# A four-layer graph network on one core: waits and instructions of both convolutions and of the weighting in another order

## The chip, the cores and the metric

One NeuronCore of a Trainium2 chip. The metric is device time in microseconds, the median of several runs of the whole kernel. Engines are named as in the profile: PE (TensorE), PEld (its weight loads), DVE (VectorE), ACT (ScalarE), POOL (GpSimd), SP (the queue that issues most transfers).

## The reference

100,000 nodes of 64 numbers and 50,000 edges, sorted by target. Four graph layers each add to `x` a function of `relu(layernorm(x))`. The change touches layer 0, two graph convolutions one after the other, and the last step of layer 1, in which messages are weighted by attention and summed:

```python
def gcn_conv(x, src, dst, W, b, n_nodes):
    deg = segment_sum(ones, dst); dinv = where(deg > 0, rsqrt(max(deg, 1)), 0)
    norm = dinv[src] * dinv[dst]
    return segment_sum((x @ W)[src] * norm[:, None], dst) + b

x = x + gcn_conv(relu(gcn_conv(h, W1, b1)), W2, b2)         # layer 0
out = segment_sum(msg * mean_attn[:, None], dst) + bias      # layer 1
x = x + relu(layernorm(out))
```

## The kernel before, in words

The 50,000 edges are laid out as 128 partitions of 392 consecutive edges and taken in 49 chunks of T = 8 columns. Every stage is a block in which each engine runs its own loop over the chunks, two buffers per tile, and the engines meet by semaphores alone. `ready(engine, sems, c)` waits until chunk c has been made; `free(engine, sems, c)` waits until the user of the same buffer, chunk c-2, is done. There is no scheduler: an engine's instructions run in the order in which its function writes them, and `leading`, `each_chunk`, `streamed` and `skewed` say how the parts of neighbouring chunks are interleaved. `leading(first, second)` writes `first(c+1)`, then `second(c)`; `each_chunk` writes one part for each chunk; `skewed` writes `front(c+1)`, `middle(c)`, `back(c+1)`, `finish(c-1)`; `streamed` writes `loads(c)`, `early(c-1)`, `late(c-4)`.

`convolution(True)` (tiles `ca_...`) is the first convolution. POOL gathers the source rows of a chunk in eight indirect transfers into `g` (392 in the stage). DVE's `front` copies the columns for index and `dinv`, then makes `off` (L1423), which marks nodes without edges and must wait until ACT's `kept` of two chunks before has been made, and only then copies `x` (L1425) and centres it. `middle` finishes the normalised rows `h_next` of the chunk before, for layer 1; `back` makes variance and `h`; `finish` sums along the eight columns (`sum_along`, L1508). PE's `turn_rows` first adds the gathered rows into `o_ps` and then transposes `h`; `product` multiplies by W1. ACT's `norm` squares `x`, takes the root and squares `u`; `product` copies `ht`, `m`, makes `kept` in eight scaled pieces (L1351), and takes the root for `u`.

`convolution(False)` (tiles `cb_...`) is the second. Its `front` scales the gathered sums, adds the bias and makes `h` (L1437). PE transposes `h` of chunk c+1, then, for chunk c, multiplies by W2 (L1391) and puts the node rows `nx` and a constant row into `o_ps` (L1400, L352). ACT's `product` copies `ht`, copies `m` (L1343), copies `ny` from `o_ps` (L1358), and then does `next_norm` for chunk c-2: the squares `usq` (L1043) and the root `usd` (L1051) of the layer norm that layer 1 needs. DVE's `middle` reduces these squares to `uvar` (L1047), and `finish` applies the root to the chunk before the last, sums along, multiplies by `dinv` of the target (L1490), adds the bias and the residual, and centres the result into `u`.

`weighted()` (tiles `w_...`) is DVE's and ACT's work on stored messages: SP loads a chunk's messages `m` and base rows, stores the raw sums `s` in `early`, and stores the finished rows `full` in `late`, four chunks after their load. `middle` on DVE writes `full` (L2067) and waits until the store of two chunks before has landed.

`carry(...)` follows each summing stage and joins sums that cross a partition's end; for the second convolution it scales what it carries by `dinv` of the target.

Of the kernel before, what the change touches and what calls it, by code (L numbers as in the profile page):

```python
# [25 lines left out]
D = 64  # L26
REL = 8
RULES = 4
T = 8
# [22 lines left out]
def at(i, k):  # L52
    return Chunk(i + k // 2, k % 2)
# [17 lines left out]
def ready(eng, sems, c, each=1):  # L71

    hold(eng, sems[c.k], (c.half + 1) * each)
# [152 lines left out]
def build(nc, A, out):  # L226
# [33 lines left out]
    with top:  # L260
# [949 lines left out]
        def convolution(first):  # L1210
# [3 lines left out]
            with ctx:  # L1214
# [105 lines left out]
                @block.scalar  # L1320
                def _(act):
                    def norm(c):
                        if first:
                            squares(act, x[c.k][:, :, :], sq[c.k][:, :, :], centred, squared, c)
                            deviation(act, var[c.k][:, :], sd[c.k][:, :], summed, rooted, c)
                            squares(act, u[c.k][:, :, :], usq[c.k][:, :, :], ucentred, usquared, c)

                    def next_root(c):
                        deviation(act, uvar[c.k][:, :], usd[c.k][:, :], usummed, urooted, c)

                    def next_norm(c):
                        squares(act, u[c.k][:, :, :], usq[c.k][:, :, :], ucentred, usquared, c)
                        next_root(c)

                    def product(c):

                        ready(act, h_turned, c)
                        free(act, m_made, c)
                        nc.scalar.activation(ht[c.k][:, :], t_ps[c.k][:, :], ACT.Copy).then_inc(ht_ready[c.k], 1)

                        ready(act, m_made, c)
                        free(act, s_ready, c)
                        nc.scalar.activation(m[c.k][:, :, :], m_ps[c.k][:, :].rearrange("p (t d) -> p t d", d=D),  # L1343
                                             ACT.Copy).then_inc(m_ready[c.k], 1)
                        if first:

                            ready(act, o_made, c)
                            ready(act, off_ready, c)
                            free(act, kept_out, c, 16)
                            for t in range(T):  # L1350
                                last = nc.scalar.activation(kept[c.k][:, t, :], o_ps[c.k][:, t * D:(t + 1) * D],  # L1351
                                                            ACT.Copy, scale=off[c.k][:, t:t + 1])
                            last.then_inc(kept_ready[c.k], 1)
                            next_root(c)
                        else:
                            ready(act, n_made, c)
                            free(act, ny_out, c, 16)
                            nc.scalar.activation(ny[c.k][:, :, :], o_ps[c.k][:, :].rearrange("p (t d) -> p t d", d=D),  # L1358
                                                 ACT.Copy).then_inc(ny_ready[c.k], 1)
                            if not (isinstance(c.half, int) and c.half == 0):  # L1360
                                next_norm(at(c.half - 1, c.k))
                    leading(act, CH, norm, product)
                    if not first:
                        next_norm(at(CH // 2 - 1, 1))
                        next_norm(at(CH // 2, 0))

                @block.tensor
                def _(pe):
                    def turn_rows(c):
                        if first:  # L1370

                            ready(pe, gathered, c, 16 * T)
                            free(pe, kept_ready, c)
                            nc.tensor.matmul(o_ps[c.k][:, :].rearrange("p (t d) -> p t d", d=D), ident[:, :],
                                             g[c.k][:, :, 0:D], start=True, stop=False, skip_group_check=True)
                            last = add_row(o_ps[c.k][:, :], ADD_INACTIVE_X2)
                            last.then_inc(o_made[c.k], 1)
                        ready(pe, h_ready, c)
                        free(pe, ht_ready, c)
                        for j in range(T // 2):  # L1380
                            last = nc.tensor.transpose(t_ps[c.k][:, j * P:(j + 1) * P],  # L1381
                                                       h[c.k][:, 2 * j:2 * j + 2, :].rearrange("p t d -> p (t d)"),
                                                       ident[:, :])
                        last.then_inc(h_turned[c.k], 1)

                    def product(c):

                        ready(pe, ht_ready, c)
                        free(pe, m_ready, c)
                        for j in range(T // 2):  # L1390
                            last = nc.tensor.matmul(m_ps[c.k][:, j * P:(j + 1) * P], ht[c.k][:, j * P:(j + 1) * P],  # L1391
                                                    wblock[:, W1_L0 if first else W2_L0, :], start=True, stop=True)
                        last.then_inc(m_made[c.k], 1)
                        if not first:

                            ready(pe, nx_in, c, 16)
                            free(pe, ny_ready, c)
                            for half in range(2):
                                part = slice(half * T * D, (half + 1) * T * D)
                                nc.tensor.matmul(o_ps[c.k][:, part], ident[:, :], nx[c.k][:, part],  # L1400
                                                 start=True, stop=False, skip_group_check=True)
                                last = add_row(o_ps[c.k][:, part], ADD_INACTIVE)
                            last.then_inc(n_made[c.k], 1)
                    leading(pe, CH, turn_rows, product)

                @block.vector
                def _(dve):
# [5 lines left out]
                    def front(c):  # L1413
                        ready(dve, gathered, c, 16 * T)
                        if first:
# [3 lines left out]
                            st.mark(dve.tensor_copy(cur[c.k][:, DINV_SRC, :], g[c.k][:, :, D + 1]))  # L1419
                            st.mark(dve.tensor_copy(slots[:, bass.ds(c.index, 1), DINV_SRC, :].rearrange("p o t -> p (o t)"),  # L1420
                                                    g[c.k][:, :, D + 1]))
                            free(dve, kept_ready, c)
                            dve.tensor_scalar(off[c.k][:, :], g[c.k][:, :, D + 1], 0.0, None,  # L1423
                                              ALU.is_equal).then_inc(off_ready[c.k], 1)
                            st.link(dve.tensor_copy(x[c.k][:, :, :], g[c.k][:, :, 0:D]))  # L1425
                            dve.sem_inc(used[c.k], 1)
                            centre(dve, st, x[c.k][:, :, :], mean[c.k][:, :], T, centred, c)
                        else:
                            st.link(dve.tensor_copy(cur[c.k][:, :, :],
                                                    slots[:, bass.ds(c.index, 1), :, :].rearrange("p o s t -> p (o s) t")))  # L1430
                            d = bc(cur[c.k][:, DINV_SRC, :], T)
# [44 lines left out]
                    def finish(c):  # L1476
# [10 lines left out]
                        sum_along(dve, st, s, m[c.k], fcur[:, SAME_PREV, :], c)  # L1487
                        if not first:

                            st.link(dve.tensor_tensor(y[c.k][:, :, :], s[c.k][:, :, :], bc(fcur[:, DINV_DST, :], T),  # L1490
                                                      ALU.mult))
                            st.link(dve.tensor_tensor(y[c.k][:, :, :], y[c.k][:, :, :], rb(B2_L0, T), ALU.add))
                            ready(dve, xd_in, c, 16)
                            st.link(dve.tensor_tensor(y[c.k][:, :, :], y[c.k][:, :, :], target[c.k][:, :, :], ALU.add))
                        dve.sem_inc(s_ready[c.k], 1)
# [20 lines left out]
        def carry(tag, raw, table=None, more=None, stats=False, base=None):  # L1516
# [3 lines left out]
            with ctx:  # L1520
# [53 lines left out]
                def _(dve):  # L1574
# [4 lines left out]
                    clear_turn(dve, st)  # L1579
                    carry_sum(dve, st, turner, tail[:, :], carried[:, :])  # L1580
                    dve.wait_ge(got, 32 if base is not None else 16)
                    if more == "scaled":

                        st.link(dve.scalar_tensor_tensor(lead[:, :], carried[:, :], slots[:, 0, DINV_DST, 0:1],
                                                         lead[:, :], ALU.mult, ALU.add))
                    else:
                        st.link(dve.tensor_tensor(lead[:, :], lead[:, :], carried[:, :], ALU.add))
                    if more is not None:
                        x, mu, sd, inv = work[:, 0:D], work[:, 2 * D + 2:2 * D + 3], work[:, 2 * D + 1:2 * D + 2], work[:, 2 * D + 3:2 * D + 4]
                        if more == "layer1":  # L1590
# [389 lines left out]
        def weighted():  # L1980
            ctx = ExitStack()
            with ctx:
# [22 lines left out]
                def _(sp):  # L2005
# [4 lines left out]
                    def early(c):  # L2010
                        ready(sp, s_ready, c)
                        sp.dma_start(edge_cols(rows(raw1), c), s[c.k][:, :, :]).then_inc(s_out[c.k], 16)
                        free(sp, y_ready, c)
                        sp.dma_start(base[c.k][:, :, :], edge_cols(rows(x1d), c)).then_inc(base_in[c.k], 16)

                    def late(c):
                        ready(sp, y_ready, c)
                        sp.dma_start(edge_cols(rows(x2), c), full[c.k][:, :, :]).then_inc(y_out[c.k], 16)
                    streamed(sp, CH, loads, early, late)
                    for k in range(2):  # L2020
                        n = CH // 2 + (1 - k)
                        sp.wait_ge(s_out[k], 16 * n)
# [924 lines left out]
```

## Time and profile before

| What | Value |
|---|---|
| Median of 3 runs | 6634.92 us (6623.7 to 6676.22) |
| Profiled execution | 6672.99 us, its span 6671.3 us |
| Busy share of the span | DVE 71%, PE 55%, POOL 48%, PEld 44%, ACT 30% |
| First convolution | gathers from 912.7 us, the last sums at 1499.4 us |
| Second convolution | gathers from 1513.0 us, the last copy at 2524.6 us |
| Weighting | loads from 3380.8 us, the last store at 3898.7 us |

Times in the profile are microseconds from the span's start; the profile comes from one execution, by the hardware profiler. "Idle before" is time in which an engine did nothing ahead of an instruction, and behind the arrow stands what ended it. Releasers are inferred from semaphore events. Busy shares mix a dozen stages with different limits, so a change in one stage is read from that stage's own rows.

### The profile page before, as it was taken

The numbers are of one execution on the slowest core, as the hardware profiler recorded it, in microseconds if no ns is written. First come the engines' busy times: TensorE is split into PE (matmuls) and PEld (weight loads), VectorE is DVE, ScalarE is ACT, GpSimd is POOL, SyncE is SP. The second block draws the span as 40 slices with busy tenths as digits, with TensorE's granted clock in tenths as the row PEclk, the third lists the DMA queues.
The fourth block names the chain that finished last, engine by engine and source line by source line (L and its number), as shares of the span: only waits on it lengthen the run. The fifth ranks groups of instructions, "written<-read, shape, count | busy, mean of one in ns | idle before, by whom it ended". The sixth has DMA issues, their size and how long they took to land. (4 is left out here: it accounts for less than half of the span.)

```text
span 6671.3 us, 83190 instructions
## 1 busy us (share of the span) xinstructions
PE 3701.0 (55%) x20524; PEld 2961.9 (44%) x20547; DVE 4719.6 (71%) x10001; ACT 1974.2 (30%) x4181; POOL 3187.8 (48%) x3171
## 2 busy tenths in 40 slices
PE   6425545543333345999800038888688985444443
PEld 3212222221111115999800037777488985444442
DVE  9868867774444445777777758888567776888886
ACT  0013323331111112444322223333233332444443
POOL 7424456655333324555200034444255554777776
PEclk8656655555555556888755559999777777666665
DMA  1136633324333333434223346666499995343342
GB/s 54 31 104 188 187 103 94 89 91 98 101 101 105 102 99 74 94 87 91 54 74 99 98 92 123 125 125 126 94 222 253 248 248 140 108 108 108 109 108 72
DMA packets 518233, 771.74 MB, mean 116 GB/s; under 512 B 191131, under 2 KB 210053, under 8 KB 518150
## 3 DMA queue, kind: packets, MB, share of 16 engines
q1 hardware_dynamic: 412430, 670.05, 29.6%
q0 software_dynamic: 101024, 99.79, 15.8%
q10 hardware_dynamic: 4696, 1.07, 0.1%
q14 instruction: 65, 0.53, 0.0%
q8 instruction: 18, 0.29, 0.0%
HBM read 426.51 MB, written 348.28 MB: 116 GB/s over the span
## 5 line engine op out<-in xcount | busy, mean ns | idle before, releaser
L811 POOL DMA_INDIRECT cb_g<-sum0a,last_i x392 | 389.8, 994 | 549.4 <-DVEq L1433 440.3
L811 POOL DMA_INDIRECT ra_g<-x,last_i x392 | 374.8, 956 | 422.2 <-DVEq L2367 312.4
L811 POOL DMA_INDIRECT rb_g<-sum2a,last_i x392 | 408.1, 1041 | 310.9 <-DVEq L2367 179.3
L811 POOL DMA_INDIRECT a_g<-h,last_i x392 | 385.9, 984 | 317.5 <-DVEq L1834 207.4
L1875 PE MATMUL rb_m_ps<-wrel,rb_by_rel 128*128 128x64 f32 x3136 | 486.3, 333 | 68.5 <-DVEq L2384 68.5
L1875 PEld LDWEIGHTS rb_m_ps<-wrel,rb_by_rel 128*128 128x128 f32 x3136 | 480.8, 248 | 75.5 <-DVEq L2384 75.5
L811 POOL DMA_INDIRECT ca_g<-x_info,src_i x392 | 389.4, 993 | 203.2 <-issue 115.0
L822 POOL DMA_INDIRECT out<-a_y,out_i x392 | 401.6, 1025 | 138.5 <-issue 118.6
L811 POOL DMA_INDIRECT a_g<-sum2b,last_i x392 | 395.3, 1008 | 119.5 <-issue 119.5
L1875 PE MATMUL a_m_ps<-wrel,a_by_rel 128*128 128x64 f32 x3136 | 418.6, 302 | 0.0
L1875 PEld LDWEIGHTS a_m_ps<-wrel,a_by_rel 128*128 128x128 f32 x3136 | 413.0, 218 | 0.0
L1381 PE MATMUL cb_t_ps<-ident,cb_h 128*128 128x128 f32 x196 | 54.6, 434 | 617.6 <-DVE cb_h L1437 617.6
L1875 PE MATMUL ra_m_ps<-wrel,ra_by_rel 128*128 128x64 f32 x3136 | 368.6, 280 | 0.0
L1875 PEld LDWEIGHTS ra_m_ps<-wrel,ra_by_rel 128*128 128x128 f32 x3136 | 367.2, 198 | 0.0
L2678 PE MATMUL a_t_ps<-ident,a_h 128*128 128x128 f32 x392 | 96.5, 427 | 478.0 <-DVEq L2786 478.0
L811 POOL DMA_INDIRECT nf_got<-in_x,idx_j x196 | 223.9, 1142 | 275.8 <-DMA xd<-nf_got 190.8
L1047 DVE TENSOR_REDUCE cb_uvar<-cb_usq 128x8 f32<-128x512 f32 x49 | 33.6, 686 | 428.9 <-ACT cb_usq L1043 428.9
L1381 PEld LDWEIGHTS cb_t_ps<-ident,cb_h 128*128 128x128 f32 x196 | 35.0, 217 | 644.7 <-DVE cb_h L1437 644.7
L1164 PE MATMUL nf_z_ps<-nf_ht,wblock 128*128 128x512 f32 x196 | 182.7, 1086 | 235.1 <-ACT nf_ht L1141 235.1
L816 POOL DMA_INDIRECT lead<-raw,lead_idx x1 | 1.0, 1006 | 652.3 <-DVE c_extra L1578 652.3
L1869 DVE SCALAR_TENSOR_TENSOR rb_by_rel<-rb_types,relid,rb_hst 128x1024 f32<-128x1024 bf16 x196 | 240.7, 1289 | 95.8 <-ACT rb_hst L2247 67.5
L389 PE MATMUL c_t_ps<-ident,turn 128*128 128x128 f32 x2 | 1.0, 476 | 550.8 <-DVEq L379 550.8
(622 smaller groups left out, 10956.5 us busy)
## 6 DMA issues: line engine op xcount, KB each, us to landing
x_info<-nf_x SPq DMA_DIRECT2D x48, 528.0 KB, 2.7
z_nodes<-nf_z SPq DMA_DIRECT2D x49, 512.0 KB, 3.0
rb_nz<-z_nodes SPq DMA_DIRECT2D x49, 512.0 KB, 13.2
nf_x<-in_x SPq DMA_DIRECT2D x48, 512.0 KB
cb_nx<-in_x SPq DMA_DIRECT2D x48, 512.0 KB
x_kept<-cb_ny SPq DMA_DIRECT2D x48, 512.0 KB, 3.7
rb_nx<-x_kept SPq DMA_DIRECT2D x48, 512.0 KB, 9.5
out<-rb_ny SPq DMA_DIRECT2D x48, 512.0 KB, 7.6
```

What stands on the lines that cost most here:

```text
L389: nc.tensor.transpose(result[:, 0:P], turn[:, :], ident[:, :]).then_inc(turned, 1)
L811: return pool.indirect_dma_start(out=tile, out_offset=None, in_=dram_t, in_offset=bass.IndirectOffsetOnAxis(ap=idx, axis=0))
L816: return pool.indirect_dma_start(out=tile, out_offset=None, in_=dram_t, in_offset=bass.IndirectOffsetOnAxis(ap=idx, axis=0), bounds_check= ...
L822: return pool.indirect_dma_start(out=dram_t, out_offset=bass.IndirectOffsetOnAxis(ap=idx, axis=0), in_=tile, in_offset=None, bounds_check= ...
L1047: dve.reduce_sum(var, sq, AX.X).then_inc(summed[c.k], 1)
L1164: last = nc.tensor.matmul(z_ps[c.k][:, j * 512:(j + 1) * 512], wblock[:, ROOT1, :], ht[c.k][:, j * 512:(j + 1) * 512], start=True, stop=True)
L1381: last = nc.tensor.transpose(t_ps[c.k][:, j * P:(j + 1) * P], h[c.k][:, 2 * j:2 * j + 2, :].rearrange("p t d -> p (t d)"), ident[:, :])
L1869: st.mark(dve.scalar_tensor_tensor(by_rel[:, rr, :], types[:, :], relid[:, rr:rr + 1], turned[:, :], ALU.is_equal, ALU.mult))
L1875: last = nc.tensor.matmul(m_ps[:, t * D:(t + 1) * D], by_rel[:, rr, t * P:(t + 1) * P], wrel[:, which, rr, :], start=(rr == 0), stop=(rr = ...
L2678: last = nc.tensor.transpose(t_ps[:, t * P:(t + 1) * P], h[c.k][:, t, :, :].rearrange("p a d -> p (a d)"), ident[:, :])
```

## The change

Six edits, in three stages:

- second convolution, PE: `turn_rows` and `product` of one chunk are written in one piece (`both`, by `each_chunk`);
- second convolution, ACT: `next_norm` of chunk c-2 stands between `ht` and `m` instead of behind `ny`; and `m` is copied in eight pieces, each scaled by `dinv` of the target. DVE's product by it and the scaled addition of `carry` go; DVE waits for `m` of chunk c-2 before it overwrites `cur`, which the pieces read;
- first convolution, DVE: `off` is made from `cur` behind the centring, so its wait for `kept` moves there;
- first convolution, ACT: the squares of `u` move from `norm` to the end of `product` of the chunk before;
- weighting, SP: the store of `full` moves from `late` into `early` of the next chunk.

```diff
                     def product(c):
...
+                        if not first and not (isinstance(c.half, int) and c.half == 0):
+                            next_norm(at(c.half - 1, c.k))
                         ready(act, m_made, c)
                         free(act, s_ready, c)
...
+                            for t in range(T):
+                                last = nc.scalar.activation(m[c.k][:, t, :], m_ps[c.k][:, t * D:(t + 1) * D], ACT.Copy,
+                                                            scale=cur[c.k][:, DINV_DST, t:t + 1])
+                            last.then_inc(m_ready[c.k], 1)
...
                             next_root(c)
+                            if not (isinstance(c.index, int) and c.index == CH - 1):
+                                next_squares(at(c.half, c.k + 1))
...
-                            if not (isinstance(c.half, int) and c.half == 0):
-                                next_norm(at(c.half - 1, c.k))
...
+                    def both(c):
+                        turn_rows(c)
+                        product(c)
+                    if first:
+                        leading(pe, CH, turn_rows, product)
+                    else:
+                        each_chunk(pe, CH, both)
...
                             centre(dve, st, x[c.k][:, :, :], mean[c.k][:, :], T, centred, c)
+                            free(dve, kept_ready, c)
+                            dve.tensor_scalar(off[c.k][:, :], cur[c.k][:, DINV_SRC, :], 0.0, None,
+                                              ALU.is_equal).then_inc(off_ready[c.k], 1)
                         else:
+                            free(dve, m_ready, c)
...
-                            st.link(dve.tensor_tensor(y[c.k][:, :, :], s[c.k][:, :, :], bc(fcur[:, DINV_DST, :], T),
-                                                      ALU.mult))
...
                     def early(c):
...
                         sp.dma_start(base[c.k][:, :, :], edge_cols(rows(x1d), c)).then_inc(base_in[c.k], 16)
+                        if not (isinstance(c.index, int) and c.index == 0):
+                            store(prev(c))
...
-                    streamed(sp, CH, loads, early, late)
+                    streamed(sp, CH, loads, early, lambda c: None)
+                    store(at(CH // 2, 0))
```

PE at the start of the second convolution, before (the digit behind a tile is its buffer, so 0 is an even chunk; `cb_t_ps` are transposes, `cb_m_ps` the product, `cb_o_ps` the node rows):

```order
L1381 MATMUL cb_t_ps0<-ident,cb_h0 128x128 x4
L1381 MATMUL cb_t_ps1<-ident,cb_h1 128x128 x4
L1391 MATMUL cb_m_ps0<-wblock,cb_ht0 128x128 x4
L1400 MATMUL cb_o_ps0<-cb_nx0,ident 128x512
L352 MATMUL cb_o_ps0<-row_parts,ones 128x512 x3
L1400 MATMUL cb_o_ps0<-cb_nx0,ident 128x512
L352 MATMUL cb_o_ps0<-row_parts,ones 128x512 x3
L1381 MATMUL cb_t_ps0<-ident,cb_h0 128x128 x4
L1391 MATMUL cb_m_ps1<-wblock,cb_ht1 128x128 x4
```

The same place after the change:

```order
L1393 MATMUL cb_t_ps0<-ident,cb_h0 128x128 x4
L1403 MATMUL cb_m_ps0<-wblock,cb_ht0 128x128 x4
L1412 MATMUL cb_o_ps0<-cb_nx0,ident 128x512
L352 MATMUL cb_o_ps0<-row_parts,ones 128x512 x3
L1412 MATMUL cb_o_ps0<-cb_nx0,ident 128x512
L352 MATMUL cb_o_ps0<-row_parts,ones 128x512 x3
L1393 MATMUL cb_t_ps1<-ident,cb_h1 128x128 x4
L1403 MATMUL cb_m_ps1<-wblock,cb_ht1 128x128 x4
```

The transposes of the next chunk have moved behind the product and the node rows of the chunk before.

ACT in the loop of the second convolution, the second of two chunks, before:

```order
L1339 ACTIVATE cb_ht<-cb_t_ps 128x512
L1343 ACTIVATE cb_m<-cb_m_ps 128x512
L1358 ACTIVATE cb_ny<-cb_o_ps 128x1024
L1043 ACTIVATE cb_usq<-cb_u 128x512
L1051 ACTIVATE cb_usd<-cb_uvar,eps 128x8
```

And after:

```order
L1343 ACTIVATE cb_ht<-cb_t_ps 128x512
L1043 ACTIVATE cb_usq<-cb_u 128x512
L1051 ACTIVATE cb_usd<-cb_uvar,eps 128x8
L1354 ACTIVATE cb_m<-cb_m_ps,cb_cur 128x64 x8
L1372 ACTIVATE cb_ny<-cb_o_ps 128x1024
```

Squares and root have moved ahead of the copy of `m`, and that copy is eight instructions that read `cur`.

DVE in the first convolution, the `front` of a chunk and the first instruction of `middle`, before:

```order
L1418 COPY last_i<-ca_g 128x8
L1419 COPY ca_cur<-ca_g 128x8
L1420 COPY slots<-ca_g 128x8
L1423 TENSOR_SCALAR ca_off<-ca_g 128x8
L1425 COPY ca_x<-ca_g 128x512
L1669 TENSOR_REDUCE ca_mean<-ca_x 128x8
L1670 SCALAR_TENSOR_TENSOR ca_x<-ca_mean,ca_x 128x512
L1443 RECIPROCAL ca_umean<-ca_usd 128x8
```

And after:

```order
L1437 COPY last_i<-ca_g 128x8
L1438 COPY ca_cur<-ca_g 128x8
L1439 COPY slots<-ca_g 128x8
L1441 COPY ca_x<-ca_g 128x512
L1682 TENSOR_REDUCE ca_mean<-ca_x 128x8
L1683 SCALAR_TENSOR_TENSOR ca_x<-ca_mean,ca_x 128x512
L1445 TENSOR_SCALAR ca_off<-ca_cur 128x8
L1463 RECIPROCAL ca_umean<-ca_usd 128x8
```

`ca_off`, which waits for ACT, has moved behind three instructions that don't.

## Rows read from the trace of the kernel before

**Rows 1.** The page: its span, GB/s in 40 slices, and the chain that ended last by engine.

```profile
span 6671.3 us, 83190 instructions
...
GB/s 54 31 104 188 187 103 94 89 91 98 101 101 105 102 99 74 94 87 91 54 74 99 98 92 123 125 125 126 94 222 253 248 248 140 108 108 108 109 108 72
...
DVE 0%; issue 0%; PE 0%; POOL 0%; DVEq 0%; ACT 0%; POOLq 0%
```

**Rows 2.** Three stretches: busy PE, PEld, DVE, ACT, POOL; granted clock, DMA share, GB/s.

```profile
924.30:1480.50 556.20, 283.39 (x808) 153.34 (x808) 399.37 (x1177) 211.60 (x661) 380.51 (x383) 0.54 0.30 88
1577.00:2478.00 901.00, 329.07 (x968) 164.40 (x968) 426.49 (x925) 131.14 (x220) 342.15 (x344) 0.58 0.37 102
3405.00:3857.00 452.00, 0.00 (x0) 0.00 (x0) 348.20 (x776) 126.76 (x430) 0.00 (x0) 0.50 0.31 100
```

**Rows 3.** Waits in the second convolution: total us, times, longest us.

```profile
DVE cb_uvar L1047 <- ACT cb_usq L1043: 404.2, 44, 11.1
```

**Rows 4.** Order of time, second convolution, one pass: start us, us, engine, line, operation [idle before].

```profile
2008.96 0.69 DVE L1437 SCALAR_TENSOR_TENSOR cb_h<-cb_x,cb_cur 128x512 f32<-128x512 f32 x1
...
2009.70 1.12 PE L1381 MATMUL cb_t_ps<-ident,cb_h 128*128 128x128 f32 x4 [12.92 <-DVE cb_h L1437]
...
2012.57 0.60 ACT L1343 ACTIVATE cb_m<-cb_m_ps 128x512 f32<-128x512 f32 x1 [12.41 <-PE cb_m_ps L1391]
...
2017.29 1.02 ACT L1358 ACTIVATE cb_ny<-cb_o_ps 128x1024 f32<-128x1024 f32 x1 [4.12 <-PE cb_o_ps L352]
...
2018.21 0.62 ACT L1043 ACTIVATE cb_usq<-cb_u 128x512 f32<-128x512 f32 x1
2018.86 0.69 DVE L1047 TENSOR_REDUCE cb_uvar<-cb_usq 128x8 f32<-128x512 f32 x1 [9.21 <-ACT cb_usq L1043]
2019.58 0.30 ACT L1051 ACTIVATE cb_usd<-cb_uvar,eps 128x8 f32<-128x8 f32 x1 [0.75 <-DVE cb_uvar L1047]
...
2027.73 0.19 DVE L1429 COPY cb_cur<-slots 128x64 f32 x1
...
2028.97 1.34 POOL L811 DMA_INDIRECT cb_g<-sum0a,last_i  x1 [10.48 <-DVEq L1433]
```

**Rows 5.** Second convolution by line: busy us, mean ns, idle before.

```profile
L1490 DVE TENSOR_TENSOR cb_y<-cb_s,cb_fcur 128x512 f32<-128x512 f32 x49 | 33.9, 692 | 1.7
...
L1047 DVE TENSOR_REDUCE cb_uvar<-cb_usq 128x8 f32<-128x512 f32 x49 | 33.6, 686 | 428.9 <-ACT cb_usq L1043 428.9
```

**Rows 6.** Order of time, the opening of the second convolution.

```profile
1538.75 1.91 PE L1391 MATMUL cb_m_ps<-wblock,cb_ht 128*128 128x128 f32 x8
...
1548.11 0.59 ACT L1339 ACTIVATE cb_ht<-cb_t_ps 128x512 f32<-128x512 f32 x1
```

**Rows 7.** GpSimd's gathers by line (first convolution, opening of the second), and `cb_g` min/median/max ns.

```profile
L811 POOL DMA_INDIRECT ca_g<-x_info,src_i x383 | 380.9, 994 | 165.5 <-issue 112.6 <-PE ca_o_ps L352 52.9
...
L811 POOL DMA_INDIRECT cb_g<-sum0a,last_i x24 | 24.0, 1001 | 7.3 <-issue 7.3
...
L811 POOL DMA_INDIRECT cb_g<-sum0a,last_i x392: 941/947/1464, 1513.0 to 2448.2; - x196
```

**Rows 8.** Order of time, first convolution, one pass.

```profile
1200.88 0.17 DVE L1423 TENSOR_SCALAR ca_off<-ca_g 128x8 f32<-128x8 f32 x1 [1.71 <-ACT ca_kept L1351]
...
1202.26 0.69 DVE L1670 SCALAR_TENSOR_TENSOR ca_x<-ca_mean,ca_x 128x512 f32<-128x512 f32 x1
...
1206.59 0.73 DVE L1473 SCALAR_TENSOR_TENSOR ca_h<-ca_x,ca_mean 128x512 f32<-128x512 f32 x1
...
1210.72 1.74 ACT L1351 ACTIVATE ca_kept<-ca_o_ps,ca_off 128x64 f32<-128x64 f32 x8
...
1212.50 0.17 DVE L1423 TENSOR_SCALAR ca_off<-ca_g 128x8 f32<-128x8 f32 x1 [1.17 <-ACT ca_kept L1351]
```

**Rows 9.** The weighting by line.

```profile
L2067 DVE SCALAR_TENSOR_TENSOR w_full<-w_y,w_base 128x512 f32<-128x512 f32 x49 | 33.9, 693 | 43.6 <-DMA x<-w_full 43.5
```

**Rows 10.** Transfers issued in the second convolution: count, KB each, median us to landing.

```profile
x_kept<-cb_ny SPq DMA_DIRECT2D x45, 512.0 KB, 3.7
```

More of the change, by code:

```diff
@@ L1325, in norm, with next_squares @@
                             deviation(act, var[c.k][:, :], sd[c.k][:, :], summed, rooted, c)
-                            squares(act, u[c.k][:, :, :], usq[c.k][:, :, :], ucentred, usquared, c)
+                            if isinstance(c.index, int) and c.index == 0:
+                                next_squares(c)
+                    def next_squares(c):
+                        squares(act, u[c.k][:, :, :], usq[c.k][:, :, :], ucentred, usquared, c)
                     def next_root(c):
@@ L1331, in next_norm @@
                     def next_norm(c):
-                        squares(act, u[c.k][:, :, :], usq[c.k][:, :, :], ucentred, usquared, c)
+                        next_squares(c)
                         next_root(c)
@@ L1339, in product @@
                         nc.scalar.activation(ht[c.k][:, :], t_ps[c.k][:, :], ACT.Copy).then_inc(ht_ready[c.k], 1)
+                        if not first and not (isinstance(c.half, int) and c.half == 0):
+                            next_norm(at(c.half - 1, c.k))
                         ready(act, m_made, c)
                         free(act, s_ready, c)
-                        nc.scalar.activation(m[c.k][:, :, :], m_ps[c.k][:, :].rearrange("p (t d) -> p t d", d=D),
-                                             ACT.Copy).then_inc(m_ready[c.k], 1)
+                        if first:
+                            nc.scalar.activation(m[c.k][:, :, :], m_ps[c.k][:, :].rearrange("p (t d) -> p t d", d=D),
+                                                 ACT.Copy).then_inc(m_ready[c.k], 1)
+                        else:
[3 more added lines that the diff above has]
+                            last.then_inc(m_ready[c.k], 1)
                         if first:
@@ L1403, in product @@
                             last.then_inc(n_made[c.k], 1)
-                    leading(pe, CH, turn_rows, product)
+                    def both(c):
+                        turn_rows(c)
+                        product(c)
+                    if first:
+                        leading(pe, CH, turn_rows, product)
+                    else:
+                        each_chunk(pe, CH, both)
                 @block.vector
@@ L1421, in front @@
                                                     g[c.k][:, :, D + 1]))
-                            free(dve, kept_ready, c)
-                            dve.tensor_scalar(off[c.k][:, :], g[c.k][:, :, D + 1], 0.0, None,
-                                              ALU.is_equal).then_inc(off_ready[c.k], 1)
                             st.link(dve.tensor_copy(x[c.k][:, :, :], g[c.k][:, :, 0:D]))
@@ L1488, in finish @@
                         if not first:
-                            st.link(dve.tensor_tensor(y[c.k][:, :, :], s[c.k][:, :, :], bc(fcur[:, DINV_DST, :], T),
-                                                      ALU.mult))
-                            st.link(dve.tensor_tensor(y[c.k][:, :, :], y[c.k][:, :, :], rb(B2_L0, T), ALU.add))
+                            st.link(dve.tensor_tensor(y[c.k][:, :, :], s[c.k][:, :, :], rb(B2_L0, T), ALU.add))
                             ready(dve, xd_in, c, 16)
@@ L1581, in _ @@
                     dve.wait_ge(got, 32 if base is not None else 16)
[L1582 to L1587, printed above, removed]
+                    st.link(dve.tensor_tensor(lead[:, :], lead[:, :], carried[:, :], ALU.add))
                     if more is not None:
@@ L2014, in early, with store @@
                         sp.dma_start(base[c.k][:, :, :], edge_cols(rows(x1d), c)).then_inc(base_in[c.k], 16)
-                    def late(c):
+                        if not (isinstance(c.index, int) and c.index == 0):
+                            store(prev(c))
+                    def store(c):
                         ready(sp, y_ready, c)
                         sp.dma_start(edge_cols(rows(x2), c), full[c.k][:, :, :]).then_inc(y_out[c.k], 16)
-                    streamed(sp, CH, loads, early, late)
+                    streamed(sp, CH, loads, early, lambda c: None)
+                    store(at(CH // 2, 0))
                     for k in range(2):
```

## The prediction

> **What bounds the kernel now.** I read the page first. Its chain of what ended last is no help: every engine has 0% of the span there, as the chain stops inside the last small stage [rows 1]. So I went by stage, with a table of busy time in three stretches: 48 passes of the first convolution take 556.20 us with VectorE busy for 399.37; 44 passes of the second take 901.00, and VectorE is busy for 426.49 of them; 44 passes of the weighting take 452.00, VectorE busy for 348.20 [rows 2]. The two convolutions do nearly the same amount of VectorE work per chunk, yet the first needs 556.2 / 48 = 11.59 us per chunk and the second 901 / 44 = 20.48. No engine fills the second one. That is a chain of waits, and the next view asks which.
>
> In the second convolution VectorE waits 404.2 us, 44 times, for ScalarE's squares `cb_usq`, that is 9.19 us per pass [rows 3]. The order of time shows why. VectorE ends `cb_h` of chunk c+1 at about 2009.65; only then does TensorE transpose it and, queued behind, multiply chunk c. ScalarE copies that product at 2012.57, after 12.41 us without work, must wait for the node matmuls until it writes `cb_ny` at 2017.29, then makes the squares of chunk c-2 at 2018.21, and VectorE, which has done nothing since 2009.65, goes on at 2018.86 [rows 4]. The inputs of those squares lay ready since VectorE's last pass. So the ring runs VectorE, TensorE, ScalarE, VectorE once per chunk, with nothing beside it.
>
> **The second convolution after.** The change cuts this ring in two places. TensorE does transpose, product and node matmuls of one chunk in one piece, so the product of chunk c no longer stands behind the transposes of chunk c+1. And ScalarE makes the squares and root of chunk c-2 ahead of the copy of `cb_m` instead of after `cb_ny`. The squares then need only VectorE's centred `cb_u`, one pass old; they run while VectorE is in the next front part. The 9.19 us go.
>
> VectorE also loses one instruction: the product with DINV_DST, x49 at 692 ns [rows 5], moves to ScalarE, which now copies `cb_m` in eight scaled pieces. Such pieces are in the trace: the eight of `ca_kept` take 1.74 us [rows 8], against 0.60 for the single copy at 2012.57 [rows 4]: 1.14 us more of ScalarE per chunk, off VectorE's path.
>
> What is late next? VectorE alone: 20.48 - 9.19 - 0.69 = 10.60 us per pass, wait for `cb_usd` included. The others must fit beneath:
> - The TensorE and ScalarE ring. TensorE now waits for `cb_ht` in the middle of its piece, and behind it stand the node matmuls and the next transposes; `cb_ht` stands behind `cb_ny` of the chunk before. In the stage's opening, product start to the end of the next `cb_ht` is 1538.75 to 1548.70, so 9.95 us [rows 6]. It fits, with 0.65 us to spare. The granted clock's mean in the later stretch is 0.58 of full speed [rows 2], so most of that work runs near the lower of the two levels (1.2 GHz) as it is, and should not get longer.
> - The scaled copy of chunk c waits for the root of chunk c-2, so for VectorE's `cb_uvar`. By VectorE's end of `cb_h`, that is 0.69 for `cb_uvar`, 0.30 for the root [rows 4], 1.74 for the pieces: done some 2.9 us after. The new wait of VectorE's front part (`cb_cur` may be overwritten only when the pieces of the chunk before the last are made) has the whole front queued behind it, but that part starts 2027.73 - 2018.86 - 0.69 = 8.2 us after [rows 4]: 5 us of cover.
> - GpSimd's gathers: eight of 1001 ns plus 7.3 / 24 = 0.30 us of issue are 10.4 us per chunk in the dense opening [rows 7]. This fits by 0.2 only, so I take a pace of 10.65 to 10.75.
> - The transfers: 102 GB/s at a share of 0.37 [rows 2] become some 195 at 0.7; the page has slices of 248 to 253 GB/s [rows 1]. SP issues the store of `cb_ny` behind that of `cb_y`, some 7 us after the end of a `cb_h`, and ScalarE needs the buffer 2.9 us after the next such end: by this estimate it has 6 us to land, and takes 3.7 [rows 10].
>
> Sum: all idle time ahead of `cb_uvar` is 428.9 us [rows 5], of which I leave 2 to the passes behind the loop; the instruction is 33.9; 427 + 34 = 461, less some 6 for a gather that comes late now and then: **455 us**. The bounds: 462 if the gathers never hold, 413 at the pace of the first rival below.
>
> **The first convolution.** One pass is 1212.50 - 1200.88 = 11.62 us from one `ca_off` to the next, and each waits for ScalarE's `ca_kept` [rows 8]. The ring is `ca_h` (ends 1207.32), transposes, product of the chunk before, copy, `ca_kept` (ends 1212.46), `ca_off`, and then the copy, mean and centring of the next chunk ahead of its `ca_h`. The change puts `ca_off` behind the centring, reading the copy of the column in `ca_cur`. The copy, mean and centring, from 1201.05 to 1202.95 and so 1.9 us [rows 8], then run while `ca_kept` is still being made. The ring falls to 11.6 - 1.9 = 9.7 us. The squares of `u` leave their place ahead of `ca_ht` and go behind the root of `ca_u`: what waits for them, `ca_uvar`, comes a pass later, behind `ca_off` and `ca_h_next`, so this costs nothing; and where they stood they lay beside TensorE's transposes, so it gains nothing.
>
> What is late next is GpSimd: 383 gathers took 380.9 us busy and 165.5 idle, of which 52.9 waited for TensorE to have read the buffer [rows 7]. Without waits they need 383 x (0.994 + 0.304) = 497 us, not 546.4: **49 us** gained. At best 67, if each gather took the median 947 ns of the second convolution [rows 7]; 25 if only a quarter of the 1.9 us comes off the ring (a pace of 11.1). Below nothing it cannot go, as nothing joins this ring.
>
> **The weighting.** `w_full` waits 43.6 us for its own store of two chunks before [rows 9], since SP issues that store only after the sums three chunks on. Now SP issues it in the pass after, as soon as it is made; it lands long before. SP's new wait has the load `w_m` of the next chunk but one behind it; that load then starts one middle part later than now and still has a whole pass (452.00 / 44 - 0.9 = 9.4 us) before it is used. **42 us**; 30 if the load is late at times, 44 at best. The carry stage trades a scaled addition for a plain one, once: nothing.
>
> **Sum.** 455 + 49 + 42 = 546 us. The profiled execution took 6672.99, so 6127; it lies 38 us above the median 6634.92, and as the waits that go hang on instruction times and order, I take the same 546 from the median: **6089 us**.
>
> **The rivals.**
> The forecast's order of events holds, but the ring of TensorE and ScalarE becomes the bound: the pieces of `cb_m` don't lie beside the node matmuls but add their 1.74 to the 9.95, a pace of 11.7. Then the second convolution gives 44 x 8.8 + 26 (the passes outside the table's stretch) = 413, and the time is 6635 - 413 - 91 = 6131. For it: only 0.65 us of slack at the lower clock. Against: the copy starts once `cb_uvar` is out, while the node matmuls run. Chance 0.09.
>
> The ring does not open: some wait I missed still makes the squares follow `cb_ny`. Then the pace is 20.48 - 0.69 + 1.14 = 20.9, which costs 20, and the two other stages give 91: 6564. Against: no such wait stands in the code. Chance 0.03.
>
> GpSimd is held up by a VectorE that is busy for (426.49 - 30) / 44 = 9.0 of 10.65 us, 0.85 (it is 0.47 in the second convolution's stretch now, [rows 2]). The gathers' median is 947 ns and the longest 1464 [rows 7]; the one that meets VectorE's front part at 2028.97 takes 1.34 us [rows 4]. If all eight took 1.34, the pace would be 8 x 1.64 = 13.1, the second convolution would give 44 x 7.4 + 26 = 351, the first nothing: 6635 - 351 - 42 = 6242. Chance 0.05. The trade turns into a loss from 22.5 / 8 = 2.8 us per gather on: were each gather held for three VectorE instructions of 0.69, it would take 0.95 + 2.07 + 0.30 = 3.3 us, a pace of 26.6, and 6635 + 44 x 6.1 - 42 = 6861. Against: the first convolution has VectorE busy for 0.72 of its stretch [rows 2] and its gathers still take 994 ns. Chance 0.02.
> On this the Trainium skill (SBUF — State Buffer, "Who interferes with whom") states that a VectorE instruction with two inputs in SBUF blocks a GpSimd instruction that reads SBUF, and the later one waits until the earlier ends. By that rule the 6242 would be the likely outcome, as most VectorE instructions of the second convolution have two inputs there. The trace agrees for single gathers and not for their mean, which is why the chance above is low.
>
> **How the numbers follow.** The forecast has 0.81, with 6060 to 6130 as its own range. The range 6040 to 6200 takes in the second-convolution bounds, the first rival, and the spread of 52 us among the runs shown; it leaves out the other rivals. A change of 1% is about what a measurement of this kernel tells from none: forecast, first rival, stretched gathers and the unopened ring (6564 is 1.1% below) are faster, together 0.97, as a hundredth goes to "same" for the last; slower 0.02.
>
> **What would show it.** Right: idle time ahead of `cb_uvar` near nothing, passes of the second convolution at 10.6 to 10.8 us, the stage some 455 us shorter; `ca_g` without waits for `ca_o_ps`; no idle ahead of `w_full`. Wrong: passes over 11.5 us, with VectorE waiting for ScalarE's copy or for a gather; mean gathers over 1.1 us; `w_am` waiting for `w_m`.

## The result, and the profile after

The changed kernel takes 6239.6 us (median of 4 runs, 6212.0 to 6252.4) against 6647.9 for the kernel before beside it: ratio 0.9379, 95% interval 0.9327 to 0.9431. It is faster, but the forecast was 6089, and 6239.6 lies outside the range of 6040 to 6200. In two later sets of runs it took 6158.4 (ratio 0.9249, interval 0.9234 to 0.9265) and 6183.7 (0.9282, 0.9247 to 0.9318). Both of these lie inside the range. The first set's interval doesn't touch the other two, and no run shows why the sets differ. So below, the length of a stage is compared first, and with the changed kernel's own spread.

Stage lengths in the profiled executions, from the first gather or load of a stage to that of the next (us):

| stage | before | after | difference | predicted |
|---|---|---|---|---|
| first convolution | 600.3 | 546.4 | -53.9 | -49 |
| second convolution | 1036.4 | 675.9 | -360.5 | -455 |
| layer 1 scores (not touched) | 831.4 | 842.9 | +11.5 | 0 |
| weighting | 534.1 | 491.7 | -42.4 | -42 |
| first relational (not touched) | 892.9 | 886.8 | -6.1 | 0 |
| second relational (not touched) | 779.4 | 798.7 | +19.3 | 0 |

One term is far off: the second convolution is 95 us short. The page shows where to look, in the eleventh to thirteenth slices.

```profile
span 6240.7 us, 83465 instructions
...
DMA  2126643336999554440333566663999974343342
GB/s 54 37 70 185 190 147 92 101 102 116 160 165 162 121 96 88 85 91 21 99 108 110 96 123 126 129 122 89 206 246 240 243 206 115 104 111 108 107 113 63
```

The DMA engines, which carry out all transfers, are busy for nine tenths there, yet move only 160 GB/s or so; the second relational stage also stands at 9 and moves 240. The same three stretches as in [rows 2] (columns: busy PE, PEld, DVE, ACT, POOL; granted clock, DMA share, GB/s):

```profile
920.00:1420.00 500.00, 271.55 (x793) 149.01 (x793) 392.04 (x1158) 200.04 (x648) 378.06 (x383) 0.57 0.36 97
1520.00:2080.00 560.00, 342.22 (x955) 150.94 (x953) 393.83 (x876) 177.78 (x527) 354.54 (x347) 0.64 0.91 164
2980.00:3430.00 450.00, 0.00 (x0) 0.00 (x0) 376.66 (x843) 137.52 (x462) 0.00 (x0) 0.50 0.34 109
```

The prediction had the second convolution at some 195 GB/s and a share of 0.7. It got 164 at 0.91. The queues of part of that stretch (1600 to 2000; packets, MB, share of 16 engines), q0 with GpSimd's gathers and q1 with SP's transfers:

```profile
q0 software_dynamic: 7944, 8.15, 50.8%
q1 hardware_dynamic: 22587, 57.63, 39.7%
```

Before, the same stretch had

```profile
q1 hardware_dynamic: 13919, 35.56, 25.3%
q0 software_dynamic: 5120, 5.25, 12.1%
```

By share x 16 engines x 400 us / packets, a gather packet took 0.121 x 16 x 400 / 5120 = 0.15 us of a DMA engine before and 0.508 x 16 x 400 / 7944 = 0.41 after: 1.55 times the packets cost 4.2 times the share, while SP's, 1.62 times as many, cost 1.57 times. The gathers' landing says the same (after; before it was 2.8/3.0/6.6):

```profile
DMA to landing us min/median/max: 3.0/7.9/15.2
```

In the kernel before, the two kinds did not meet in the pass of [rows 4]: 2010.5 to 2020.5 holds gathers alone and 2020.5 to 2031 SP's transfers alone:

```profile
q0 software_dynamic: 253, 0.26, 25.0%
```

```profile
q1 hardware_dynamic: 718, 1.84, 49.0%
```

After, 1776 to 1786 holds both:

```profile
q0 software_dynamic: 199, 0.21, 60.2%
q1 hardware_dynamic: 517, 1.27, 37.3%
```

Who waits after the change, in the second convolution by line (busy us, mean ns, idle before and what ended it):

```profile
L811 POOL DMA_INDIRECT cb_g<-sum0a,last_i x392 | 400.2, 1021 | 213.6 <-issue 119.0 <-DVEq L1453 91.6 <-POOLq L281 3.0
...
L1372 ACT ACTIVATE cb_ny<-cb_o_ps 128x1024 f32<-128x1024 f32 x49 | 50.2, 1024 | 280.8 <-DMA x_kept<-cb_ny 241.7 <-PE cb_o_ps L352 39.1
...
L1047 DVE TENSOR_REDUCE cb_uvar<-cb_usq 128x8 f32<-128x512 f32 x49 | 33.4, 682 | 76.1 <-ACT cb_usq L1043 76.1
...
L1449 DVE COPY cb_cur<-slots 128x64 f32 (+1 forms) x49 | 9.8, 200 | 55.9 <-DMA cb_g<-sum0a,last_i 55.7
```

The ring has opened: VectorE's wait for `cb_usq` falls from 428.9 us [rows 5] to 76.1. In its place ScalarE waits 241.7 us for the store of `cb_ny` to land, and VectorE 55.7 for gathers. In the order of time (start, us, engine, line, operation, idle before):

```profile
1775.46 0.33 SPq L1289 DMA_DIRECT2D x_kept<-cb_ny  x1
...
1787.99 3.31 SPq L1289 DMA_DIRECT2D x_kept<-cb_ny  x1
...
1792.40 1.02 ACT L1372 ACTIVATE cb_ny<-cb_o_ps 128x1024 f32<-128x1024 f32 x1 [14.44 <-DMA x_kept<-cb_ny]
...
1793.33 0.59 ACT L1343 ACTIVATE cb_ht<-cb_t_ps 128x512 f32<-128x512 f32 x1
1793.80 0.63 ACT L1043 ACTIVATE cb_usq<-cb_u 128x512 f32<-128x512 f32 x1
...
1794.46 0.69 DVE L1047 TENSOR_REDUCE cb_uvar<-cb_usq 128x8 f32<-128x512 f32 x1 [8.11 <-ACT cb_usq L1043]
...
1806.85 1.02 ACT L1372 ACTIVATE cb_ny<-cb_o_ps 128x1024 f32<-128x1024 f32 x1 [9.03 <-DMA x_kept<-cb_ny]
```

With two buffers each copy waits for the store before the last: the one issued at 1775.46 lets ScalarE go on at 1792.40, that of 1787.99 at 1806.85, 17 and 19 us later, where a store took 3.7 us to land [rows 10]. ScalarE stands still for 14.44 us, and behind it are `cb_ht` and the squares that VectorE wants. Even SP's issue at 1787.99 takes 3.31 us. The two other parts went as forecast:

```profile
L811 POOL DMA_INDIRECT ca_g<-x_info,src_i x383 | 378.9, 989 | 121.9 <-issue 117.4 <-PE ca_o_ps L352 4.6
```

The gathers' wait for TensorE is gone, 52.9 us to 4.6 [rows 7]. In the weighting the 43.6 us ahead of `w_full` [rows 9] are gone too:

```profile
L2083 DVE SCALAR_TENSOR_TENSOR w_full<-w_y,w_base 128x512 f32<-128x512 f32 x49 | 33.9, 692 | 1.7
```

### The profile page after: what moved, and what is told of

Same layout as the page of the kernel before. It is cut to its first block and busy times, and to the rows that moved or that the text cites. A ratio compares the mean times of both kernels' runs of the same rounds, so it can differ in the third digit from the quotient of the medians.

```text
span 6240.7 us, 83465 instructions
## 1 busy us (share of the span) xinstructions
PE 3717.4 (60%) x20547; PEld 2945.3 (47%) x20547; DVE 4685.7 (75%) x9952; ACT 2019.1 (32%) x4524; POOL 3195.2 (51%) x3171
## 5 line engine op out<-in xcount | busy, mean ns | idle before, releaser
L811 POOL DMA_INDIRECT cb_g<-sum0a,last_i x392 | 400.2, 1021 | 213.6 <-issue 119.0
L2694 PEld LDWEIGHTS a_t_ps<-ident,a_h 128*128 128x128 f32 x392 | 76.9, 224 | 492.8 <-DVEq L2802 492.8
L1882 DVE SCALAR_TENSOR_TENSOR a_by_rel<-a_types,relid,a_ts_ps 128x1024 f32<-128x1024 bf16 x196 | 238.0, 1277 | 67.5 <-PE a_td_ps L1809 56.4
L1882 DVE SCALAR_TENSOR_TENSOR ra_by_rel<-ra_types,relid,ra_ts_ps 128x1024 f32<-128x1024 bf16 x196 | 237.6, 1273 | 10.0 <-PE ra_td_ps L2315 9.9
```

What stands on the lines that cost most here:

```text
L811: return pool.indirect_dma_start(out=tile, out_offset=None, in_=dram_t, in_offset=bass.IndirectOffsetOnAxis(ap=idx, axis=0))
L1882: st.mark(dve.scalar_tensor_tensor(by_rel[:, rr, :], types[:, :], relid[:, rr:rr + 1], turned[:, :], ALU.is_equal, ALU.mult))
L2694: last = nc.tensor.transpose(t_ps[:, t * P:(t + 1) * P], h[c.k][:, t, :, :].rearrange("p a d -> p (a d)"), ident[:, :])
```

## The experiments

Two theories of the missing 95 us. The ring is the closed chain of waits that the prediction describes; the landing of a transfer is the moment at which its data has arrived. **A**: one late landing holds the ring, that of `cb_ny`'s store, because SP issues it late; mend SP's order and the rest comes. **B**: gathers and large transfers hold each other up on the DMA engines, and the landing is only where it shows. All edits are to the changed kernel and are shown in short; "stage" is the second convolution (of the changed kernel 675.9, 653.5 and 665.3 us in its three sets; the expectations have the first as 676.6).

**The store of `cb_ny` issued as soon as it is made.**

```diff
  early(c):   load of nx, then
+             keep(at(c.half - 1, c.k))   # ready(ny_ready), store to x_kept
  late(c):
-             ready(sp, ny_ready, c)
-             sp.dma_start(nodes_of(x_kept, c), ny[c.k]...)
```

> The changed kernel, with SP storing cb_ny of a chunk as soon as it is made (in early, ahead of the wait for the sums), not some 14 us later. Theory A (a ring through one landing: ScalarE waits for the store of x_kept of two chunks before, 241.7 us in all, and cb_ht and the squares stand behind it): the wait falls below 60 us, and the second convolution, 676.6 us from its first gather to the next stage's first gather, comes to 580 to 610. Theory B (the 16 DMA engines are full, 0.91 share, so the number of packets sets the pace): 660 to 690, and the wait goes elsewhere.

> The store of cb_ny early, now timed. If the 16 us that its stage was shorter in one look are real: 6175 to 6200, 20 to 60 us below the changed kernel. If they were the spread between runs: within 15 us of it.

6184.5 in a single run (stage 659.9); timed beside the changed kernel, 6155.8 (ratio 0.9258, interval 0.9237 to 0.9280) against 6158.4 (0.9249, 0.9234 to 0.9265): no difference, with a stage of 650.4. Both stages are far from A's 580 to 610 and at or a little under B's 660 to 690. The wait that A blames is gone and the time stays. By line, of the timed kernel:

```profile
L1378 ACT ACTIVATE cb_ny<-cb_o_ps 128x1024 f32<-128x1024 f32 x49 | 51.6, 1053 | 38.3 <-PE cb_o_ps L352 38.3
...
L1047 DVE TENSOR_REDUCE cb_uvar<-cb_usq 128x8 f32<-128x512 f32 x49 | 33.2, 679 | 2.1 <-ACT cb_usq L1043 2.1
...
L1455 DVE COPY cb_cur<-slots 128x64 f32 (+1 forms) x49 | 10.6, 216 | 82.0 <-DMA cb_g<-sum0a,last_i 81.9
```

VectorE now waits for the gathers instead, 81.9 us. That is against A.

> The changed kernel as it is, once more, beside the two versions that might beat it. Every theory: 6210 to 6255 us, a stage of the second convolution of 665 to 685.

It took 6158.4, with a stage of 653.5: below both bounds, and the 16 us by which the early store's stage was shorter in its single run were within this spread.

**Fewer bytes on SP's queue.**

```diff
 thin_store:  ny[c.k][0:parts(c), 0:2, :]    in place of  [.., :, :]
 thin_load:   nx[c.k][0:parts(c), 0:2 * D]   in place of  [.., :]
 thin_both:   both
```

> The changed kernel, storing only 2 of the 16 node columns of cb_ny (448 KB less per chunk; the later stage reads the input x instead of x_kept, so the result lacks layer 0's and 1's part for nodes without edges). Theory A: the landing is short, the wait for it under 40 us, the second convolution 570 to 610 us. Theory B: 22% of the bytes go, so 560 to 600 too. It tells A from B only beside the thin load.

> The changed kernel, loading only 2 of the 16 node columns cb_nx (448 KB less per chunk; the node rows left out are stale or zero). Theory A: the store still lands late, the second convolution 640 to 680 us. Theory B: as with the thin store, 560 to 600.

> Load of cb_nx and store of cb_ny both carry 2 of 16 columns (the later stage reads x in place of x_kept). Theory B, the DMA engines' load sets the pace: each alone gave 54 us of the stage, both give about 95 until VectorE's own 10.6 us per pass takes over, a stage of 575 to 600, with x_kept's wait under 40 us. Theory A, one late landing: as nothing more stands in the store's way than in the thin store alone, the stage stays at 610 to 625.

Stages 622.0, 621.0 and 593.4; times 6153.7, 6147.7 and 6122.8, one run each. Neither theory's numbers were met by one thin transfer alone: both stages lie above B's 560 to 600, the thin store's above A's 570 to 610 as well, with a wait for `x_kept` of 116.6 us where A had under 40, and the thin load's below A's 640 to 680. But the thin load, which does nothing for the store's landing but leave bytes out, gives as much as the thin store, and that is against A. With both thin, `x_kept`'s wait is 1.1 us and the gathers set the pace: GpSimd waits for nothing but its own issue. Here B's 575 to 600 was met, and A's 610 to 625 was not.

**Fewer or narrower gathers.**

```diff
 half_gathers:    for t in range(T // 2):  gather(pool, g[c.k][:, t, :], sum0a, ...)
 narrow_gathers:  for t in range(T):       gather(pool, g[c.k][:, t, 0:D // 2], sum0a as rows of 32, ...)
```

> GpSimd gathers 4 of the 8 columns of cb_g in the second convolution, the others stay zero; SP's transfers are as they are. Theory B in the form that gathers and large transfers hold each other up on the engines: the stage falls to 575 to 610 and x_kept's wait from 241.7 to under 80 us. Rival: SP's own transfers and their order set the pace and the gathers only suffer from it: the stage stays above 640 and x_kept's wait above 180.

> All 392 gathers of the second convolution, but of 32 columns (128 bytes a row, from the first half of the table; the other 32 columns stay zero). Half the gathers took the stage to 556 us and the landing to 3.7. If the gathers' bytes fill the engines: stage 560 to 600, q0's share in the stretch under 30%. If their number (rows, descriptors) does: stage 650 to 685, q0's share 45% or more.

Half the gathers: stage 556.0, still below B's 575 to 610, `x_kept`'s wait 5.4 us, landing 3.7, and SP's full transfers run through. Half the bytes of every gather: stage 655.1, as if nothing had been done. The queues from 1600 to 2000, first with half the gathers, then with narrow ones:

```profile
q1 hardware_dynamic: 26460, 67.06, 49.3%
q0 software_dynamic: 4238, 4.35, 11.5%
```

```profile
q0 software_dynamic: 8336, 4.28, 49.9%
q1 hardware_dynamic: 23893, 61.01, 40.2%
```

The same 4.3 MB cost 11.5% in 4238 packets and 49.9% in 8336. So it is not the gathers' bytes that count beside the large transfers, but their number (of rows or of transfers, which no run parts). Half the gathers also spare GpSimd half its instructions, so this run alone does not price the transfers. It does show what VectorE needs at most: from its first `cb_h` at 1470.5 to its last at 1961.1 it takes 10.22 us per chunk.

**Smaller pieces of the large transfers.**

```diff
-  sp.dma_start(nx..., nodes_of(A["x"], c)).then_inc(nx_in[c.k], 16)
+  for part in range(2):      # early_quarters: range(4), with the early store
+      cols = slice(part * TN // 2, (part + 1) * TN // 2)
+      sp.dma_start(nx...[:, cols, :], nodes_of(A["x"], c)[:, cols, :]).then_inc(nx_in[c.k], 16)
   (the store of cb_ny alike)
```

> The same bytes of cb_nx and cb_ny in two transfers of 8 columns each, so in packets of half the size or twice as many. If a gather waits for one packet of the other queue on its engine, and so for that packet's size: gathers land sooner (median under 7 us, 7.9 after the change) and the stage falls to 640 to 665. If bytes alone count: 670 to 685. If the number of packets counts: above 690.

> The early store, and the load of cb_nx and the store of cb_ny in four transfers of 4 columns each. If the packets that a gather meets on its engine hold it by their size: gathers land sooner than with the early store alone (median under 6.5 us), and the stage falls to 620 to 645, the time to 6130 to 6160. If bytes alone set the pace: as the early store, stage 655 to 670. If SP's many issues or the number of packets cost: stage above 680.

Stage 661.7 and 657.8, time 6163.5 and 6177.1 (ratio 0.9268, interval 0.9246 to 0.9291): within the changed kernel's spread. The first landed in the range that the theory of packet sizes had asked for, but the changed kernel's own 653.5 takes the meaning from that, and the quarters missed theirs: landing 8.1 us, not under 6.5.

```profile
q0 software_dynamic: 8290, 8.51, 49.8%
q1 hardware_dynamic: 52899, 61.39, 46.6%
```

SP's packets shrank from 57.63 MB / 22587 = 2.6 KB to 1.2 KB, and a gather packet still costs 0.38 us. The Trainium skill (DMA: Bandwidth & Descriptors, "Queues, rings and completion order") says that an engine serves the queues in turn, one whole packet each. If the recorded packets are the ones meant, smaller neighbours should have helped by that rule; here they don't.

**Which edit opened the ring.**

```diff
 pe_leading:  leading(pe, CH, turn_rows, product)     in place of  each_chunk(pe, CH, both)
 act_late:    next_norm(at(c.half - 1, c.k)) after cb_ny, as before, not ahead of cb_m
 both_late:   both
```

> The changed kernel with TensorE's old order in the second convolution (transposes of the next chunk ahead of the product). The ring through the landing lies on ScalarE and SP: theory A expects 660 to 690 us, as now. Theory C (taking a chunk in one piece ties the product to ScalarE's late cb_ht, and that is the loss against the forecast): 570 to 620. If TensorE's order is what opened the old ring, it goes back to 900 or more.

> ScalarE takes the squares and root of chunk c-2 after cb_ny again, as before, while TensorE keeps its one piece. If ScalarE's move is what opened the ring (my reading, since pe_leading changed nothing): VectorE waits for cb_usq again at least 250 us, and the stage of the second convolution, 676.6 us after the change, goes back to 850 to 1040. If TensorE's one piece opened it: the stage stays at 660 to 720.

> TensorE's and ScalarE's order of the second convolution both as before; the product with the factor stays on ScalarE. If each of the two moves alone opens most of the ring: only now the stage goes back to 950 to 1060, with VectorE waiting over 330 us for cb_usq. If ScalarE's move was the one that counts: as with ScalarE's alone undone, 720 to 780.

> The changed kernel on the chip of nodes_later and both_late, for the comparison. Every theory: a second convolution of 650 to 680, 6150 to 6245 us.

Stages 670.3, 743.1 and 1035.1, one run each; 665.3 for the changed kernel beside the last. The 670.3 is against theory C, which asked for 570 to 620. My reading that ScalarE's move alone opens the ring missed: without it the stage is 743.1, not 850 to 1040. Only with both undone is it closed again, with ScalarE's product waiting as in the kernel before:

```profile
L1352 ACT ACTIVATE cb_m<-cb_m_ps,cb_cur 128x64 f32<-128x64 f32 x392 | 85.8, 330 | 560.7 <-PE cb_m_ps L1403 555.5 <-DVEq L1510 5.2
...
L1047 DVE TENSOR_REDUCE cb_uvar<-cb_usq 128x8 f32<-128x512 f32 x49 | 33.6, 686 | 460.7 <-ACT cb_usq L1043 460.7
```

So either cut opens it: ScalarE's is worth all of it, TensorE's all but 67 to 90 us, and TensorE's adds nothing to ScalarE's (670.3 against 653.5 to 675.9), as far as shows while the transfers hold the pace.

**The same work with the node transfers elsewhere.** The weighting has TensorE and GpSimd idle and a DMA share of 0.34. The load, matmuls, copy and store of the nodes go there.

```diff
 convolution(first=False): load of nx, node matmuls, copy to ny, store to x_kept removed
 weighted():
+  SP:      after the load of m:      load of nx;  after the store of full:  store of ny
+  TensorE: per chunk: ident x nx, ADD_INACTIVE row
+  ScalarE: after the deviation of c: ny = copy of o_ps
```

> The whole work on the nodes (load of cb_nx, node matmuls, copy to cb_ny, store to x_kept) moves from the second convolution into the weighting, where TensorE and GpSimd do nothing and the transfers' share is 0.33. Theory B, the node transfers and the gathers hold each other up: the second convolution falls to 575 to 600, the weighting rises from 492 by 0 to 15, and the time lies 45 to 90 us below the changed kernel's on this chip. Theory A, late landings and the order of the queues, with the load of no weight: the second convolution stays above 625.

Stage 582.2 against 665.3, weighting 502.1 against 491.2: 83.1 - 10.9 = 72 us. The time is 6110.7 (6 runs, ratio 0.9164, interval 0.9134 to 0.9194) against 6183.7 (0.9282, 0.9247 to 0.9318): 73 us, and the intervals don't touch. It beats both kernels. That the two agree within 1 us is luck: in the profiled executions the untouched layer 1 scores took 833.1 us here and 804.8 in the changed kernel. Its second convolution by line, and the queues from 1600 to 2000:

```profile
L811 POOL DMA_INDIRECT cb_g<-sum0a,last_i x392 | 402.4, 1027 | 130.5 <-issue 127.5 <-POOLq L281 3.0
...
L1047 DVE TENSOR_REDUCE cb_uvar<-cb_usq 128x8 f32<-128x512 f32 x49 | 33.2, 678 | 2.1 <-ACT cb_usq L1043 2.1
```

```profile
q0 software_dynamic: 9253, 9.49, 31.4%
q1 hardware_dynamic: 15984, 29.11, 22.0%
```

The gathers, more of them per us than in any kernel above, now cost 0.22 us a packet, and GpSimd waits for nobody. This edit also takes 1.02 us of copies per chunk off ScalarE and the node matmuls off TensorE; but `thin_both` keeps those and its stage comes within 11 us, so the transfers carry most of the 83.

## Why the prediction was wrong

- **The ring**: right that it goes: 428.9 us of waiting fell to 76.1, and these hang on the store's landing (2.1 with the early store). The prediction credited two cuts together, and either alone would have done most of it.
- **VectorE alone, 10.60 us**: 10.22 with half the gathers.
- **TensorE and ScalarE, 9.95**: no run shows them as the bound. `thin_both`, with all their work, keeps 11.1 per chunk.
- **GpSimd's gathers, 10.4 per chunk**: mis-sized. Where GpSimd never waited, 1027 + 127.5 / 391 = 1.353 us per gather make 10.8, the pace of `nodes_later`; `thin_both` has 11.1. Together with the rest, the stage without the node transfers' bytes is 593.4, where the prediction implied 1036.4 - 455 = 581: 12 us.
- **The transfers: the step that failed.** "by this estimate it has 6 us to land, and takes 3.7" carried over a landing from a stage whose gathers and large transfers took turns. In the kernel before, GpSimd idled 440.3 us in that stage, waiting for VectorE, and in the pass shown above SP's transfers had the DMA engines to themselves. The ring had kept them apart; opening it put them side by side. The share became 0.91, not 0.7, stores took 17 and 19 us, and the pace was 12.6 (`cb_h` from 1476.5 to 2082.9, by 48), not 10.7, with VectorE waiting 55.7 us for gathers where the sum had some 6: the prediction's own sign of being wrong. That is 675.9 - 593.4 = 82 of the 95 us; by the two later sets, 60 of 72 and 72 of 84.
- **First convolution and weighting**: 53.9 for 49 and 42.4 for 42. The weighting went as worked out; the first convolution's pass fell from 11.61 to 10.49 us (first to last `ca_h`, by 48).
- **The rest of the 150 us**: by the profiled executions the gain is 6673.0 - 6242.4 = 431, not 546. Of these 115, the second convolution has 95; the untouched stages took 25 more and the first convolution gave 5 back. The other 36 are the base: the 546 was read from an execution 38 us above the median and taken off the median. That the two later sets came inside the range is in part luck: their second convolutions were as described 72 and 84 us short, while the untouched scores ran in 813.4 and 804.8 us, 18 and 27 less than before.
- **The rival that named 6242** came within 3 us by luck, as its mechanism was another. It had gathers of 1.34 us on GpSimd and no gain in the first convolution; the gathers take 1021 ns, and the first convolution gained 53.9. What was held up was their landing, not GpSimd. The Trainium skill's rule (SBUF — State Buffer, "Who interferes with whom"), which stood behind that rival, shows here at most as a mean of 1083 ns, with half the gathers and VectorE busy for 398.50 of 480 us.

What stays open: by what mechanism a gather packet becomes 2.7 times as long beside large transfers. The number of gathers matters, their bytes and the neighbours' packet size do not. Nor is it the amounts alone: in `act_late` a gather packet cost 0.208 x 16 x 400 / 7279 = 0.18 us beside 52.95 MB of SP's, at 0.92 of the changed kernel's amounts of both. Nor is it a busier VectorE: it worked 397.67 of 480 us in `nodes_later`, where a packet cost 0.22, and 336.67 in the changed kernel. Nothing here says more.

## What to carry to other kernels

When a change closes the gaps in a stage, its transfers are squeezed as well: before carrying over a landing time, add up who shares the engines in the shorter pass, and ask whether the old waits had kept gathers and large transfers apart; the queues of one pass, read in two short windows, show it. Where removing one wait only moves it to another, the bound is behind both; look for a stage with idle DMA engines to take the load.

## What was not expected of the hardware

- Gathers of 256-byte and of 128-byte rows cost the same: 50.8% and 49.9% of the engines.
- SP's issue of `cb_ny`'s store, 0.33 us in the median before and 0.40 at most, took up to 4.06 us after.
- The layer 1 scores, with the same code everywhere, took 791.4 us in one kernel (`split_nodes`; granted clock 0.87 over the stage, 3136 matmuls of 284 ns) and 842.9 in the changed one (0.78, 305 ns). Three executions of the changed kernel alone took 804.8 to 842.9.
